# TensorE's program for the paired tiles rolled into a loop, with the rows made half a block at a time

## The edit

TensorE's program for the first three pairs (tiles 0 to 5) stays written out; the 25 pairs of tiles 6 to 55 become a loop of five turns with five pairs (ten tiles) in its body, on TensorE alone. Waits in the body compare a semaphore with a value worked out from the turn, and the matmul that adds `x` reads its operand at an address from a register. So that the body is the same in each turn, the sums go to banks in the order 0, 1, 0, 1, 2, and every pair has the same row work: `to_rows` now makes two tiles' rows (half a block) in each pair from a staging buffer `half_sum`, which ScalarE fills with a strided copy; ScalarE then copies the rows from PSUM to `rows_sb`, from where VectorE's statistics and the normalisation read them. VectorE's statistics and GpSimd's power come some tiles later than they did. Cut to its core:

```diff
+    LOOP = 3
+    BANKS = (0, 1, 2) + (0, 1, 0, 1, 2) * ((PAIRS - LOOP) // RING)
+    HALF = TPB // 2
+        half_sum = sb("half_sum", [P, HALF, P])
+        rows_sb = sb("rows_sb", [P, 2, TPB, F])
-        acc = [pb(f"acc{i}", [P, ROWS]) for i in range(2)]
-        rows_ps = [pb(f"rows_ps{i}", [P, TPB, F]) for i in range(2)]
+        acc = [pb(f"acc{i}", [P, ROWS]) for i in range(3)]
+        rows_ps = pb("rows_ps", [P, ROWS])
...
+            def stage(j):
+                b, t = j // 2, j % 2 * HALF
+                if j > 0:
+                    act.wait_ge(rows_ready, j)
+                act.wait_ge(sum_left, (b + 1) * TPB)
+                nc.scalar.copy(half_sum[:, :, :],
+                               sum_t[:, b % 2, :].rearrange("m (p t) -> m t p", t=TPB)[:, t:t + HALF, :]
+                               ).then_inc(half_ready, 1)
+
+            def keep_rows(j):
+                b, t = j // 2, j % 2 * HALF
+                if b >= 2:
+                    act.wait_ge(normed_ready, b - 1)
+                act.wait_ge(rows_ready, j + 1)
+                nc.scalar.copy(rows_sb[:, b % 2, t:t + HALF, :].rearrange("p t f -> p (t f)"),
+                               rows_ps[:, 0:HALF * F]).then_inc(rows_left, 1)
...
             for i in range(PAIRS):
+                if i >= 2:
+                    keep_rows(i - 2)
                 act.wait_ge(tile_done, 2 * i + 2)
-                if t == 0 and b >= 2:
-                    act.wait_ge(rows_ready, b - 1)
...
-                if t == 0 and b >= 2:
-                    normalise(b - 2)
+                if i >= 1:
+                    stage(i - 1)
+                if i >= 5 and i % 2:
+                    normalise((i - 5) // 2)
...
-            def add_x(n, bank, column=0):
-                a, v = divmod(n * VPT, SQ)
+            def add_x(sums, a, v):
                 for e in range(2):
-                    nc.tensor.matmul(at, ident[:, e * F:(e + 1) * F], x_t[:, v:v + VPT, a, :],
+                    nc.tensor.matmul(at, ident[:, e * F:(e + 1) * F], x_t[:, bass.ds(v, VPT), a, :],
                                      start=False, stop=False)
-            def to_rows(b):
-                pe.wait_ge(sum_left, (b + 1) * TPB)
-                if b >= 2:
-                    pe.wait_ge(normed_ready, b - 1)
-                for t in range(TPB):
-                    last = nc.tensor.matmul(rows_ps[b % 2][:, t, :],
-                                            sum_t[:, b % 2, :].rearrange("m (p t) -> m t p", t=TPB)[:, t, :],
+            def to_rows(j):
+                pe.wait_ge(half_ready, j + 1)
+                for t in range(HALF):
+                    last = nc.tensor.matmul(rows_ps[:, t * F:(t + 1) * F], half_sum[:, t, :],
                                             fold[:, :], start=True, stop=True)
...
-            for i in range(PAIRS):
-                b, t = divmod(2 * i, TPB)
-                if i >= 2:
-                    pe.wait_ge(sum_left, 2 * i - 2)
-                pe.wait_ge(part_turned, (2 * i + 2) * SPT)
+            def take_pair(i, like):
+                pe.wait_ge(part_turned, (i * 2 + 2) * SPT)
                 for chunk in range(CHUNKS):
-                    last = multiply_pair(i, chunk)
+                    last = multiply_pair(like, chunk)
                     if chunk == 1:
                         for half in range(2):
-                            add_x(2 * i + half, acc[i % 2], (1 - half if wraps(i) else half) * P)
-                    elif chunk == CHUNKS // 4 and t == 0 and b > 0:
-                        to_rows(b - 1)
+                            at = (1 - half if wraps(like) else half) * P
+                            add_x(bank(2 * like)[:, at:at + P], i // 8, i % 8 * (2 * VPT) + half * VPT)
+                    elif chunk == CHUNKS // 4 and like >= 2:
+                        if like >= LOOP:
+                            pe.wait_ge(rows_left, i - 2)
+                        to_rows(i - 2)
                 last.then_inc(tile_done, 2)
+            for i in range(LOOP):
+                take_pair(i, i)
+            with nc.Fori(0, (PAIRS - LOOP) // RING, 1, engines=[ENG.PE]) as turn:
+                for like in range(LOOP, LOOP + RING):
+                    i = turn * RING + like
+                    pe.wait_ge(sum_left, i * 2 - 2)
+                    take_pair(i, like)
...
-                dve.wait_ge(rows_ready, b + 1)
+                dve.wait_ge(rows_left, 2 * b + 2)
-                    last = nc.vector.bn_stats(stats[:, t, :], rows_ps[b % 2][:, t, :])
+                    last = nc.vector.bn_stats(stats[:, t, :], rows_sb[:, b % 2, t, :])
...
-                if b < BLOCKS - 2:
-                    if t == 2 and b >= 2:
-                        row_shift(b - 2)
-                    if t == 2 and b > 0:
-                        row_stats(b - 1)
...
+                if t == 0 and b >= 2:
+                    row_stats(b - 2)
+                elif t == 2 and b >= 2 or n == END - 1:
                     row_shift(b - 2)
...
-                if n >= 11 and (n - 11) % TPB == 0:
-                    block_rstd((n - 11) // TPB)
+                if n >= 3 * TPB and n % TPB == 0:
+                    block_rstd(n // TPB - 3)
```

More of the change, by code:

```diff
@@ L19, in gnn_residual_layernorm @@
     int32 = mybir.dt.int32
+    ENG = mybir.EngineType
     ALU = mybir.AluOpType
@@ L49, in gnn_residual_layernorm @@
     MAGIC = 0x5F3759DF - (1 << 31)
+    assert len(BANKS) == PAIRS and VPT * 2 * 8 == SQ
     assert XP == 2 * SQ and CHUNKS == XP and 2 * QUAD >= XP * F
@@ L95, in gnn_residual_layernorm @@
         minus_one = sb("minus_one", [P, POOLED])
-        acc = [pb(f"acc{i}", [P, ROWS]) for i in range(2)]
-        rows_ps = [pb(f"rows_ps{i}", [P, TPB, F]) for i in range(2)]
+        acc = [pb(f"acc{i}", [P, ROWS]) for i in range(3)]
+        rows_ps = pb("rows_ps", [P, ROWS])
         xt_ps = acc
         h_ps = [pb(f"h_ps{g}", [P, GROUP * 2 * F]) for g in range(2)]
-        late_ps = [h_ps[0], h_ps[1], pb("late_ps0", [P, F]), pb("late_ps1", [P, F])]
+        late_ps = [h_ps[0], h_ps[1], pb("late_ps0", [P, ROWS]), pb("late_ps1", [P, ROWS])]
         x_landed = sem("x_landed")
@@ L120, in gnn_residual_layernorm @@
         sum_left = sem("sum_left")
+        half_ready = sem("half_ready")
         rows_ready = sem("rows_ready")
+        rows_left = sem("rows_left")
+        late_rows_ready = sem("late_rows_ready")
         stats_ready = sem("stats_ready")
@@ L163, in done_with, with bank @@
             return n // 2 * 2 + 2 if n < PAIRED else n + 1
+        def bank(n):
+            return acc[BANKS[n // 2] if n < PAIRED else n % 2]
         block = ctx.enter_context(nc.Block())
@@ L204, in normalise @@
                 for t in range(TPB):
-                    last = nc.scalar.activation(normed[:, b % 2, t, :], rows_ps[b % 2][:, t, :], ACT.Identity,
+                    last = nc.scalar.activation(normed[:, b % 2, t, :], rows_sb[:, b % 2, t, :], ACT.Identity,
                                                 bias=shift[:, b % 2, t:t + 1], scale=rstd[:, b % 2, t:t + 1])
@@ L223, in _ @@
                         nc.scalar.activation(sum_t[:, b % 2, (t + half) * P:(t + half + 1) * P],
-                                             acc[i % 2][:, (1 - half) * P:(2 - half) * P],
+                                             bank(2 * i)[:, (1 - half) * P:(2 - half) * P],
                                              ACT.Identity, bias=bias_col[:, 0:1]).then_inc(sum_left, 1)
                 else:
-                    nc.scalar.activation(sum_t[:, b % 2, t * P:(t + 2) * P], acc[i % 2][:, 0:2 * P], ACT.Identity,
+                    nc.scalar.activation(sum_t[:, b % 2, t * P:(t + 2) * P], bank(2 * i)[:, 0:2 * P], ACT.Identity,
@@ L228, in _ @@
                                          bias=bias_col[:, 0:1]).then_inc(sum_left, 2)
-                if t == 0 and b >= 2:
-                    normalise(b - 2)
+                if i >= 1:
+                    stage(i - 1)
+                if i >= 5 and i % 2:
+                    normalise((i - 5) // 2)
             for n in range(PAIRED, TILES):
                 b, t = divmod(n, TPB)
+                if n == PAIRED:
+                    keep_rows(PAIRS - 2)
+                elif n == PAIRED + 1:
+                    keep_rows(PAIRS - 1)
+                elif b == LAST and t == 1:
+                    keep_rows(PAIRS)
+                    keep_rows(PAIRS + 1)
@@ L233, in _ @@
                 act.wait_ge(tile_done, n + 1)
-                if t == 0:
-                    act.wait_ge(rows_ready, b - 1)
-                nc.scalar.activation(sum_t[:, b % 2, t * P:(t + 1) * P], acc[n % 2][:, 0:P], ACT.Identity,
+                nc.scalar.activation(sum_t[:, b % 2, t * P:(t + 1) * P], bank(n)[:, 0:P], ACT.Identity,
                                      bias=bias_col[:, 0:1]).then_inc(sum_left, 1)
-                if t == 0:
-                    normalise(b - 2)
-                elif t == 1 and b == LAST:
+                if n == PAIRED:
```

(76 more changed lines are left out.)

## The program it belongs to

```python
h = x @ W
out = adj @ h + b
y = x + out
result = (y - mean(y)) / sqrt(var(y) + 1e-5)      # over the 64 columns of a row
```

## Baseline

| what | value |
|---|---|
| time, median of 3 runs | 669.67 us (669.58 to 670.31) |
| profiled execution: time, span | 670.0 us, 668.1 us |
| VectorE busy | 607.5 us, 91% |
| TensorE matmuls busy | 546.7 us, 82%, 5184 matmuls |
| GpSimd busy | 275.3 us, 41% |
| ScalarE busy | 47.8 us, 7% |
| DMA moved | 273.40 MB, mean 409 GB/s |

### Its profile

One profiled execution on the slowest core, in us unless ns is written; L12 is line 12 of the kernel. 1 busy time (PEld: TensorE's weight loads), 2 busy tenths in 40 slices (PEclk: granted clock), 3 DMA queues, 4 the chain that ended last, 5 costly groups with the idle time before them and its releaser, 6 DMA issues.

```text
span 668.1 us, 11450 instructions
## 1 busy us (share of the span) xinstructions
PE 546.7 (82%) x5184; PEld 411.8 (62%) x5184; DVE 607.5 (91%) x429; ACT 47.8 (7%) x145; POOL 275.3 (41%) x336
## 2 busy tenths in 40 slices
PE   4688796978879699695987968799596996998896
PEld 4565564656556467464665646567464664697796
DVE  2899999999899899998999999998998999999997
ACT  3400000000000000010010000000010000000020
POOL 7603435153452524535054451434525145357510
PEclk9898798998889989798997989989798997999998
DMA  8999999999999999999999999999999999999991
GB/s 355 424 420 420 421 421 420 420 421 421 421 423 419 421 421 422 421 421 422 419 421 422 418 423 421 420 422 421 420 415 422 421 412 423 417 422 418 417 396 63
DMA packets 41184, 273.40 MB, mean 409 GB/s; under 512 B 5296, under 2 KB 7216, under 8 KB 9264
## 3 DMA queue, kind: packets, MB, share of 16 engines
q0 software_dynamic: 38016, 268.45, 96.7%
q1 hardware_dynamic: 2880, 4.20, 1.8%
q10 hardware_dynamic: 240, 0.03, 0.0%
HBM read 270.57 MB, written 2.10 MB: 408 GB/s over the span
## 4 chain that ended last, share of the span: by engine, by line
PE 43%; DMA 36%; POOL 9%; DVE 7%; issue 4%; ACT 0%; POOLq 0%; DVEq 0%
PE acc L277 35%; DMA ring<-in_adj_dram,quarter 32%; DVE ring L408 7%; POOL ring L458 6%; DMA ring<-in_adj_dram,piece 4%; PE rows_ps L300 4%; PE acc L282 3%; POOL ring L521 2%; PE acc L291 1%; POOL quarter L452 0%; POOL rstd L485 0%; DVE slope L395 0%; DVE stats L357 0%; DVE root L399 0%; PE late_ps L307 0%
## 5 line engine op out<-in xcount | busy, mean ns | idle before, releaser
L408 DVE STREAM_TRANSPOSE ring<-ring 128x2048 f32<-128x2048 f32 (+1 forms) x264 | 587.3, 2238 | 54.6 <-DMA ring<-in_adj_dram,quarter 53.6
L277 PE MATMUL acc<-ring,h 128*64 128x256 f32 x3584 | 436.5, 400 | 99.3 <-DVE ring L408 98.5
L277 PEld LDWEIGHTS acc<-ring,h 128*64 128x64 f32 x3584 | 294.9, 145 | 219.5 <-issue 109.3
L458 POOL DMA_INDIRECT ring<-in_adj_dram,quarter x248 | 234.5, 946 | 348.4 <-PE acc L277 282.6
L282 PE MATMUL acc<-ring,h 128*64 128x128 f32 x1024 | 59.8, 274 | 6.6 <-DVE ring L408 6.6
L282 PEld LDWEIGHTS acc<-ring,h 128*64 128x64 f32 x1024 | 56.9, 137 | 8.1 <-issue 7.4
L227 ACT ACTIVATE sum_t<-acc,bias_col 128x256 f32<-128x256 f32 x22 | 10.4, 473 | 420.9 <-PE acc L277 375.1
L300 PEld LDWEIGHTS rows_ps<-fold,sum_t 128*128 128x128 f32 x120 | 29.1, 328 | 5.3 <-issue 5.3
L300 PE MATMUL rows_ps<-fold,sum_t 128*128 128x64 f32 x120 | 31.2, 403 | 0.0
L291 PEld LDWEIGHTS acc<-x_t,ident 128*64 128x64 f32 x256 | 19.9, 180 | 6.0 <-issue 4.8
L205 ACT ACTIVATE normed<-rows_ps,shift,rstd 128x64 f32<-128x64 f32 x60 | 19.3, 408 | 1.5 <-DVE shift L370 1.5
(11 more groups left out here) (41 smaller groups left out, 37.5 us busy)
## 6 DMA issues: line engine op xcount, KB each, us to landing
ring<-in_adj_dram,quarter POOLq DMA_INDIRECT x248, 18.0
ring<-in_x_dram SPq DMA_DIRECT2D x1, 2048.0 KB, 8.1
out_dram<-normed SPq DMA_DIRECT2D x15, 128.0 KB, 7.0
ring<-in_adj_dram,piece POOLq DMA_INDIRECT x16, 28.5
out_dram<-late_normed SPq DMA_DIRECT2D x4, 32.0 KB, 1.6
w<-in_L_gnn_W_dram ACTq DMA_DIRECT2D x2, 16.0 KB, 6.3
bias_col<-in_L_gnn_b_dram ACTq DMA_DIRECT2D x1, 0.2 KB, 7.7
```

The costliest lines, as they stand in the source:

```text
L277: return nc.tensor.matmul(acc[i % 2][e * F:(e + 1) * F, 0:2 * P], h[:, chunk, :], rows, start=(chunk < 2), stop=(chunk >= CHUNKS - 2))
L408: return nc.vector.transpose(at, at)
L458: pool.indirect_dma_start(ring[:, s, n % RING, :], None, adj_quarters, bass.IndirectOffsetOnAxis(ap=quarter[:, j:j + 1], axis=0),).then_in ...
```

## Measured

The edit hardly moved the run time (-0.42%).

The changed kernel takes 666.81 us (median of 6 runs, 666.72 to 668.46), the kernel before 669.95 us (median of 6 runs): a ratio of 0.9958, with a 95% interval of 0.9945 to 0.9970. By the medians it is faster by 3.1 us; the ratio goes by the means, and one run of the changed kernel took 668.46 us where the other five lie within 0.3 us. The spans of the two profiled executions differ by 2.9 us (668.1 and 665.2).

What follows compares the result with a forecast made beforehand. The prediction took the DMA engines, at 421 GB/s, to bound the rewritten stretch. Row work off the path at 0 us and mostly hidden jumps gave 669.67 + 0.3, forecast as 670.0 us, with 8 chances in 10 for 667.8 to 673.5.

Steps and rivals of the forecast that it cites:

- The DMA engines bound the kernel, and TensorE has slack: Middle of the kernel: DMA busy all the time at 421 GB/s; 6 to 8 us of queued work is slack TensorE may use.
- The loop would be fetched again in each turn, so that the DMA saves nothing: TensorE's loop: a body of five pairs, about 92 KB, is fetched again each turn, so the DMA saves nothing.
- Fetched once, it would save about half of the 0.4%, 1.4 us: Alternative for TensorE's loop: if fetched only once, about half of the instruction queue's 0.4% is saved, 1.4 us.
- A jump would stall up to 7.0 us, mostly hidden: TensorE's four jumps back: a fetch under full queues may take 7.0 us, about the slack; 0 to 1 us in all.
- The order of small work at the end shifts by less than 1 us: End of the kernel: the order of small work shifts, by less than 1 us.
- The strongest way to slower, 675.7 us,: Loop turns: the jump's stall outlasts the slack by 1.5 us in each of four turns, delaying loads: 675.7 us.

## Review

### Why the prediction was wrong

It forecast no change, 670.0 us, with 667.8 to 673.5 as the range; 666.81 was measured. **The main cause:** the body of TensorE's loop is fetched in its first turn alone, where the program written out is fetched from end to end, and those fetches had delayed the loads. The instruction queue carried 19 blocks of 16 KB instead of 40, none between 190 and 590 us; the last whole tile (tile 61) was there 4.2 us earlier (631.94 against 636.13 us) and the last piece of the last tile 3.1 us earlier (653.98 against 657.08 us). VectorE took that piece up 0.2 us late: 3.1 - 0.2 = 2.9 us, the difference of the profiled spans. The same kernel with the loop written out took 671.27 us, and its last piece landed at 657.06 us.

- *The DMA engines bound the kernel, and TensorE has slack.* Right. They moved 421 GB/s in the middle before and 422 after, while TensorE was busy 9.4 us longer. Doubling the row work in the kernel before did not delay the last whole tile (635.94 against 636.13 us); the 2.1 us that it cost (672.02 us) came in the ending. One reading was off: 7.0 us was TensorE's longest wait for VectorE alone, and VectorE's longest wait for a load was 10.9 us, the first load of all; nothing was worked out from it.
- *The loop would be fetched again in each turn, so that the DMA saves nothing.* This is the step that failed. Nothing in the rows said it. Five pairs are about 700 matmuls, and 0.66 MB for 5184 matmuls makes that 89 KB (the prediction had 92); this body was fetched in the first turn and then held. With a body of ten pairs, twice as long, 43 blocks were fetched and the kernel took 671.19 us. The Trainium skill, Runtime: NRT & Kernel Launch, Instruction fetch mechanics, gives TensorE an instruction memory of 128 KiB, filled in blocks of 16 KiB; the two loops agree, 89 KB held and 178 KB not. The same section says that a jump beyond a window of two such blocks forces a fetch; here the jumps back over 89 KB forced none, and the measurement decides.
- *Fetched once, it would save about half of the 0.4%, 1.4 us.* Mis-sized by two to three: 3.1 us at the last piece, 4.2 at the last whole tile. The share is a mean over 16 engines, and the load waits for the last of them. A block's packet took 1.07 us and set the loads back by about 1.5 us in the sum of the 16 engines' delays, and the blocks seem to fall on half of the engines: by the 16 increments of a load's semaphore, eight engines stood 3.6 to 5.8 us behind the first at tile 56. Twenty-one blocks at 1.5 us, over eight engines instead of sixteen, are 3.9 us by this estimate; 4.2 were measured at the last whole tile. Eight extra loads of 16.4 KB, put into the changed kernel, support it: 667.80 us as 16 rows each, 669.09 us as 17 rows, where one report fell 1.5 us behind all others and the last whole tile came 1.2 us later. That a block goes to one engine, and which, no record names.
- *A jump would stall up to 7.0 us, mostly hidden.* No stall could be seen, though one shorter than the wait for VectorE would not show. All four pairs that TensorE jumps back to started when VectorE released them, after 2.56 to 4.22 us; the timeline of TensorE in the changed kernel, for the first pair of the second and of the third turn (idle time before it in brackets):

```profile
192.95 0.65 PE L326 MATMUL acc<-ring,h 128*64 128x256 f32 x4 [2.56 <-DVE ring L467]
...
293.24 1.12 PE L326 MATMUL acc<-ring,h 128*64 128x256 f32 x4 [3.08 <-DVE ring L467]
```

- *The order of small work at the end shifts by less than 1 us.* Right for the changed kernel, where the order costs at most 0.2 us, but by luck. The statistics of the last block but one moved behind the first half of tile 62, and VectorE there waited 1.26 us for rows that TensorE makes in the middle of tile 61. It still took up the last piece only 0.2 us after this had landed, since the lead of the loads had shrunk to 3.1 us by then. With the loop written out the order costs 1.3 us, the whole difference of that kernel from the one before (671.27 and 669.96 us).
- *The strongest way to slower, 675.7 us,* did not come about: the loop with a body of ten pairs, which jumps and fetches, ran as fast as the same program without a jump (671.19 and 671.27 us).

Not tried: the loop with the row work of before, since two tiles a pair, four a block and a ring of five do not repeat within a body that is held. So what the loop gives by itself is measured only between the two kernels with the new row work, 4.2 us in their spans (665.2 and 669.4 us); that it would be nearer to 3.1 us with the row work of before, by which the last piece came earlier, is an estimate.

### What to carry to other kernels

Where the DMA engines bound a kernel, don't price the instruction queue's line by its share of all engines alone (1.4 us here, where 3.1 to 4.2 were gained): a block delays the engine that gets it, and each load is as late as its last engine. A loop pays there if its body stays on the engine, and the count of blocks, not the form of the loop, tells whether it does. Dips in the load rate are no loss by themselves; look at when the last part of a load lands, and at when the engine that waits for it takes it up.

### What the runs showed of the hardware

- A loop of five pairs on TensorE (about 89 KB) fetched no block in 400 us; a loop of ten fetched 43 blocks in the whole kernel, three more than the program written out.
- A fetched block of 16 KB delayed the loads by about 1.5 us in the sum of the engines' delays (medians 1.4 to 1.6 us in seven traces), more than its packet's 1.07 us and than the 0.6 us that 16 KB take at a sixteenth of 421 GB/s.
- With loads always queued, the first and the last of a load's 16 reports kept their distance for 37 tiles when no program was fetched (3.3 to 3.6 us from tile 19 to tile 56); in the kernel before, where it grew to 6.6 us, it shrank by 0.5 us or more only where the load rate dipped.
